# Sorting edges into buckets: 16-bit one-hots with the tiles innermost, weights in three bf16 parts, and another order of each engine's work

## The diff under test

The change acts on `sort_edges` and on the tables that `prepare` makes for it.

- The one-hots of bucket, row and column, the tables that they are compared with, and the edges' values become bf16, with the 14 tiles as the innermost dimension. One-hots and placed values are then read by TensorE and GpSimd with a step of 14 elements.
- The weight is cut into three bf16 parts. `place` does its product in bf16 with 80 columns for each tile where it was float32 with 48, and VectorE (`weights_of`) adds the three parts, where ScalarE copied the weight.
- Row and column are found from one number by rounding, without integer operations. The sum over earlier equal edges in a set goes into the same reduction as the rank.
- A slot is counted row by row over all 16 columns, so the four lists of a set are interleaved: consecutive lines of a bucket come from different lists.
- GpSimd does `picked` of the next set at the beginning of its turn and waits for VectorE's bucket one-hot of the set after it; before, it lay between the second and the third scatter. VectorE makes that one-hot at the beginning of its turn, and `starts_of` and the twins at its end. TensorE fetches each list sooner.

```diff
-ROUND = 8388608.0
+ROUND = 12582912.0
+PARTS = 5
...
-        self.hi = sb("hi", [P, s.set_cols])
-        self.values = sb("values", [P, s.set_cols, 3])
+        self.hi = sb("hi", [P, s.set_cols], BF16)
+        self.values = sb("values", [P, PARTS, s.set_cols], BF16)
...
+            dve.tensor_copy(sorting.values[:, 0, :], srel).then_inc(finished, 1)
+
+            dve.wait_ge(set_weights_loaded, 16)
+            left = sweight[:]
+            for k in range(2, PARTS):
+                dve.tensor_copy(sorting.values[:, k, :], left).then_inc(part_ready, 1)
+                if k < PARTS - 1:
+                    dve.wait_ge(part_ready, 2 * k - 3)
+                    dve.tensor_tensor(rest[:, k - 2], left, sorting.values[:, k, :], ALU.subtract).then_inc(part_ready, 1)
+                    left = rest[:, k - 2]
+                    dve.wait_ge(part_ready, 2 * k - 2)
+            dve.wait_ge(part_ready, 2 * (PARTS - 2) - 1)
...
+        bucket_of = sb("a_bucket_of", [P, B, TILES], BF16)
...
+        row = sb("a_row", [P, TILES], BF16)
+        row_hot = sb("a_row_hot", [P, P, TILES], BF16)
...
+        sent = sb("a_sent", [P, PARTS, SLOTS, TILES], BF16)
...
+                if not isinstance(m, int) or 0 < m < s.sets - 1:
+                    pool.wait_ge(hot_ready, m + 2)
                 passed(pool, kept)
-                pool.tensor_tensor(picked[:], hot[:, u], own_rank[:, u, :].unsqueeze(1).to_broadcast([P, TILES, B]),
+                pool.tensor_tensor(picked[:, :, 0:B], hot[:, u].rearrange("p b t -> p t b"),
+                                   own_rank[:, u, :].unsqueeze(1).to_broadcast([P, TILES, B]),
                                    ALU.mult).then_inc(picked_ready, 1)
...
-            pool.iota(place_of[:], pattern=[[1, LISTS * P]], base=0, channel_multiplier=0,
...
-            pool.iota(line_of[:], pattern=[[P, LISTS]], base=0, channel_multiplier=1,
+            pool.iota(col_at[:], pattern=[[1, SLOTS], [0, TILES]], base=0, channel_multiplier=0,
+                      allow_small_or_imprecise_dtypes=True).then_inc(made, 1)
+            pool.iota(place_of[:].rearrange("p (g l) -> p g l", g=LISTS), pattern=[[1, LISTS], [LISTS, P]], base=0,
+                      channel_multiplier=0, allow_small_or_imprecise_dtypes=True).then_inc(made, 1)
+            pool.iota(line_of[:], pattern=[[1, LISTS]], base=0, channel_multiplier=LISTS,
                       allow_small_or_imprecise_dtypes=True).then_inc(made, 1)
...
-            pick(1, 1)
 
             def one(n, q, turn):
+                if has(n + 1):
+                    pick(n + 1, (q + 1) % 2)
                 pool.wait_ge(target_ready, n + 1)
...
-                    if g == 2 and has(n + 2):
-                        pick(n + 2, q % 2)
...
-                    done = pe.matmul(ps_count[:, 0:B], ident[:], hot[:, u, t, :], start=t == 0, stop=t == TILES - 1)
+                    done = pe.matmul(ps_count[:, 0:B], ident[:], hot[:, u, :, t], start=t == 0, stop=t == TILES - 1)
...
-                pe.wait_ge(weight_ready, m + 1)
+                if not isinstance(m, int) or m > 0:
+                    pe.wait_ge(weight_ready, m)
+                    pe.wait_ge(low_ready, m)
                 pe.wait_ge(sent_ready, m + 1)
                 pe.wait_ge(row_hot_ready, m + 1)
                 for t in range(TILES):
-                    done = pe.matmul(ps_sent[:, 0:3 * SLOTS], row_hot[:, t, :], sent[:, t].rearrange("p v c -> p (v c)"),
+                    done = pe.matmul(ps_sent[:, 0:PARTS * SLOTS], row_hot[:, :, t], sent[:, :, :, t].rearrange("p v c -> p (v c)"),
...
             def one(n, q, turn):
+                if has(n + 1):
+                    lines_of(n + 1)
+                spread(n, q % 2, 0)
+                spread(n, q % 2, 1)
+                fetch(n, q, 0, turn)
+                spread(n, q % 2, 2)
+                fetch(n, q, 1, turn)
+                spread(n, q % 2, 3)
                 if has(n + 2):
                     count(n + 2, q % 2)
-                spread(n, q % 2, 0)
-                spread(n, q % 2, 1)
-                if has(n + 1):
-                    lines_of(n + 1)
-                spread(n, q % 2, 2)
-                fetch(n, q, 0, turn)
+                fetch(n, q, 2, turn)
                 if has(n + 2):
                     ranks(n + 2)
-                spread(n, q % 2, 3)
-                for g in range(1, LISTS):
-                    fetch(n, q, g, turn)
+                fetch(n, q, 3, turn)
                 if has(n + 2):
                     starts_of(n + 2)
                 if has(n + 1):
                     place(n + 1)
...
-                act.activation(weight[:, q % 2, :], ps_sent[:, 2 * SLOTS:3 * SLOTS], ACT.Copy).then_inc(weight_ready, 1)
...
             def one(n, q, turn):
+                keep_rows(n, q, 0)
+                keep_rows(n, q, 1)
                 if has(n + 2):
                     keep_counts(n + 2)
-                keep_rows(n, q)
+                keep_rows(n, q, 2)
+                keep_rows(n, q, 3)
...
-                dve.tensor_tensor(sooner_twin[:], twin[:], sooner[:], ALU.mult).then_inc(sooner_ready, 1)
-                dve.wait_ge(sooner_ready, m + 1)
-                dve.reduce_sum(twins[:], sooner_twin[:], AX.X).then_inc(twins_ready, 1)
+                if not isinstance(m, int) or m > 0:
+                    dve.wait_ge(place_ready, m)
+                dve.tensor_tensor(picked[:, :, B:B + TILES], twin[:], sooner[:], ALU.mult).then_inc(sooner_ready, 1)
...
             def buckets_of(m, u):
...
-                    dve.wait_ge(picked_ready, m)
+                    dve.wait_ge(picked_ready, m - 1)
                 at = sorting.hi[:, bass.ds(m * TILES, TILES)]
-                dve.tensor_tensor(hot[:, u], bucket_of[:].unsqueeze(1).to_broadcast([P, TILES, B]),
-                                  at.unsqueeze(2).to_broadcast([P, TILES, B]), ALU.is_equal).then_inc(hot_ready, 1)
+                dve.tensor_tensor(hot[:, u], bucket_of[:], at.unsqueeze(1).to_broadcast([P, B, TILES]),
+                                  ALU.is_equal).then_inc(hot_ready, 1)
 
             def ranks_of(m):
-                dve.wait_ge(picked_ready, m + 2)
-                dve.reduce_sum(rank[:], picked[:], AX.X).then_inc(rank_ready, 1)
-
-            def slots_of(m):
-                dve.wait_ge(twins_ready, m + 1)
-                dve.wait_ge(rank_ready, m + 1)
-                dve.tensor_tensor(slot[:], rank[:], twins[:], ALU.add).then_inc(slot_ready, 1)
+                dve.wait_ge(picked_ready, m + 1)
+                dve.wait_ge(sooner_ready, m + 1)
+                dve.reduce_sum(place[:], picked[:], AX.X).then_inc(place_ready, 1)
 
             def parts_of(m):
-                dve.wait_ge(slot_ready, m + 1)
-                dve.tensor_scalar(row[:], slot[:], 2, P - 1, ALU.logical_shift_right, ALU.bitwise_and).then_inc(row_ready, 1)
-                dve.tensor_scalar(list_at[:], slot[:], 9, 2, ALU.logical_shift_right, ALU.logical_shift_left).then_inc(parts_ready, 1)
-                dve.tensor_single_scalar(run_at[:], slot[:], RUN - 1, ALU.bitwise_and).then_inc(parts_ready, 1)
-                dve.wait_ge(parts_ready, m * 2 + 2)
-                dve.tensor_tensor(col[:], list_at[:], run_at[:], ALU.bitwise_or).then_inc(col_ready, 1)
+                dve.wait_ge(place_ready, m + 1)
+                dve.tensor_scalar(row[:], place[:], ROUND, ROUND, ALU.add, ALU.subtract).then_inc(row_ready, 1)
+                dve.wait_ge(row_ready, m + 1)
+                dve.tensor_tensor(col[:], place[:], row[:], ALU.subtract).then_inc(col_ready, 1)
 
             def places_of(m):
-                dve.wait_ge(row_ready, m + 1)
                 dve.wait_ge(placed, m + 1)
-                dve.tensor_tensor(row_hot[:], row_of[:].unsqueeze(1).to_broadcast([P, TILES, P]),
-                                  row[:].unsqueeze(2).to_broadcast([P, TILES, P]), ALU.is_equal).then_inc(row_hot_ready, 1)
+                dve.tensor_tensor(row_hot[:], row_of[:], row[:].unsqueeze(1).to_broadcast([P, P, TILES]),
+                                  ALU.is_equal).then_inc(row_hot_ready, 1)
                 dve.wait_ge(col_ready, m + 1)
-                dve.tensor_tensor(col_hot[:], col_of[:].unsqueeze(1).to_broadcast([P, TILES, SLOTS]),
-                                  col[:].unsqueeze(2).to_broadcast([P, TILES, SLOTS]), ALU.is_equal).then_inc(col_hot_ready, 1)
+                dve.tensor_tensor(col_hot[:], col_of[:], col[:].unsqueeze(1).to_broadcast([P, SLOTS, TILES]),
+                                  ALU.is_equal).then_inc(col_hot_ready, 1)
                 dve.wait_ge(col_hot_ready, m + 1)
-                dve.tensor_tensor(sent[:], col_hot[:].unsqueeze(2).to_broadcast([P, TILES, 3, SLOTS]),
-                                  sorting.values[:, bass.ds(m * TILES, TILES), :].unsqueeze(3).to_broadcast([P, TILES, 3, SLOTS]),
+                dve.tensor_tensor(sent[:], col_hot[:].unsqueeze(1).to_broadcast([P, PARTS, SLOTS, TILES]),
```

(127 more changed lines are left out.)

3 lines of the change are left out of this document (removed).

## The program it belongs to

```python
gathered = edge_weight[:, None] * x[dst]
ax = jax.ops.segment_sum(gathered, src, num_segments=12500)
x = _layernorm(x + ax @ W + b)
...
u = segment_sum(x[src], dst) + segment_sum(edge_attr, dst)
out = relu(u @ W1 + b1) @ W2 + b2 + x
x = _layernorm(x + _layernorm(out) * gamma + beta)
```

## The kernel as it stood

| | |
|---|---|
| time, median of 3 runs | 4569.42 us (4566.81 to 4570.34) |
| the profiled execution: its own time | 4560.92 us |
| the profiled execution: span in the trace | 4559.1 us |
| busy over the span | PE 3458.8 us (76%), VectorE (DVE) 2885.4 (63%), GpSimd (POOL) 2782.7 (61%), ScalarE (ACT) 980.0 (21%) |
| mean granted TensorE clock | 0.827 of full speed |

### Its profile

One profiled execution on the slowest core, in us unless ns is written; L12 is line 12 of the kernel. 1 busy time (PEld: TensorE's weight loads), 2 busy tenths in 40 slices (PEclk: granted clock), 3 DMA queues, 4 the chain that ended last, 5 costly groups with the idle time before them and its releaser, 6 DMA issues. The chain is left out here.

```text
span 4559.1 us, 83919 instructions
## 1 busy us (share of the span) xinstructions
PE 3458.8 (76%) x25402; PEld 3283.7 (72%) x25402; DVE 2885.4 (63%) x6546; ACT 980.0 (21%) x3750; POOL 2782.7 (61%) x2390
## 2 busy tenths in 40 slices
PE   1888888888888888799996666766666666666666
PEld 1888888888888888699995566666666666666665
DVE  3999999999999999677775244344334334434333
ACT  0333333333333333222220011111111111111111
POOL 1566666656565666421115777777777777777775
PEclk9888887888788888799998688788777787888887
DMA  8122222222222222388883333333333333333332
GB/s 289 72 76 78 78 76 75 76 75 76 75 78 76 77 76 75 138 284 285 283 283 123 103 110 106 108 109 106 110 107 106 110 107 107 110 106 106 110 106 82
DMA packets 209635, 539.58 MB, mean 118 GB/s; under 512 B 46204, under 2 KB 99708, under 8 KB 197053
## 3 DMA queue, kind: packets, MB, share of 16 engines
q1 hardware_dynamic: 62063, 254.46, 16.6%
q0 software_dynamic: 91328, 237.87, 16.3%
q10 hardware_dynamic: 56206, 46.80, 3.2%
HBM read 370.48 MB, written 168.47 MB: 118 GB/s over the span
## 5 line engine op out<-in xcount | busy, mean ns | idle before, releaser
L1256 POOL DMA_INDIRECT r_rows<-x_rows,r_index x1664 | 1582.4, 951 | 529.2 <-issue 482.7
L1274 PE MATMUL r_ps_sum<-r_hot,r_rows 128*128 128x128 f32 x3328 | 613.5, 341 | 669.7 <-DMA r_rows<-x_rows,r_index 669.0
L702 POOL DMA_INDIRECT lines<-a_rows,a_target x476 | 684.8, 1439 | 639.6 <-ACT a_rows L844 570.7
L1274 PEld LDWEIGHTS r_ps_sum<-r_hot,r_rows 128*128 128x128 f32 x3328 | 523.5, 240 | 747.2 <-DMA r_rows<-x_rows,r_index 745.3
L1354 DVE TENSOR_TENSOR ut<-ut,r_ps_sum 128x128 f32 x208 | 60.1, 289 | 1124.1 <-PE r_ps_sum L1274 1124.1
L773 PE MATMUL a_ps_rows<-a_window,a_at_hot 128*128 128x128 f32 x3808 | 694.1, 350 | 23.9 <-ACT a_rows L844 22.8
L844 ACT ACTIVATE a_rows<-a_ps_rows,a_weight 128x128 f32<-128x128 f32 x1904 | 531.7, 373 | 772.5 <-PE a_ps_rows L773 770.8
L773 PEld LDWEIGHTS a_ps_rows<-a_window,a_at_hot 128*128 128x128 f32 x3808 | 640.6, 258 | 42.0 <-ACT a_rows L844 37.9
L1271 PE MATMUL r_ps_sum<-r_hot,r_attr 128*128 128x128 f32 x3328 | 596.4, 339 | 22.6 <-DVE r_hot L1338 22.1
L1271 PEld LDWEIGHTS r_ps_sum<-r_hot,r_attr 128*128 128x128 f32 x3328 | 555.2, 252 | 34.6 <-DVE r_hot L1338 22.4
L1077 PE MATMUL b_ps_ax<-b_hot,b_part 128*128 128x128 f32 x3920 | 462.6, 278 | 32.8 <-DVE b_hot L1132 30.9
(11 more groups left out here) (161 smaller groups left out, 3864.9 us busy)
## 6 DMA issues: line engine op xcount, KB each, us to landing
b_part<-lines SPq DMA_DIRECT2D x98, 1320.0 KB, 6.2
r_attr<-edge_attr_dram SPq DMA_DIRECT2D x207, 512.0 KB, 3.5
r_rows<-x_rows,r_index POOLq DMA_INDIRECT x1664, 2.5
lines<-empty_line ACTq DMA_DIRECT2D x6, 4224.0 KB, 32.6
a_window<-x_dram SPq DMA_DIRECT2D x119, 64.0 KB, 1.9
lines<-a_rows,a_target POOLq DMA_INDIRECT x476, 3.0
b_xin<-x_dram ACTq DMA_DIRECT2D x97, 64.0 KB, 3.4
x_rows<-x_sb ACTq DMA_DIRECT2D x97, 64.0 KB
```

Of the source, the lines that this page charges most:

```text
L702: pool.indirect_dma_start(lines, bass.IndirectOffsetOnAxis(target[:, q, g:g + 1], 0), rows[:, q, g, :], None)\
L1256: pool.indirect_dma_start(rows[:, q, t, :], None, x1_rows, bass.IndirectOffsetOnAxis(index[:, q, t:t + 1], 0)).then_inc(rows_gathered[q], 16)
L1274: done = pe.matmul(ps_sum[u][:, 0:WIN], rows[:, 2 * u + h, t, :], hot[:, 2 * u + h, t, :], start=False, stop=h == 1 and t == HALF - 1)
```

## Measured

The kernel needs nearly the same time, 0.43% more.

The changed kernel takes 4586.17 us (median of 6 runs, 4582.06 to 4587.96) against 4566.75 us (6 runs): ratio 1.0043, 95% interval 1.0032 to 1.0053. It is slower by 0.43%, where 7% less had been forecast. The profiled execution took 4587.28 us, its span is 4585.2 us.

A forecast was written before the change was run, and what follows sets the result against it. VectorE led at 13.7 of 15.0 us a set, TensorE close behind; after the change a closed chain with waits was to give 12.1 us. 2.9 x 119 = 345 us less, 4225; predicted 4230 us, between 4130 and 4370.

The forecast's parts named there:

- VectorE's part: Sorting sets: VectorE's 13.7 us of work a set falls by 1.9, 2.0 and 1.0 to about 10 us.
- The small operation that took 2.06 us: VectorE's add of 99x1 elements to fill, sitting out GpSimd's pick; the new order saves about 1.9 us a set.
- the half that was assumed: VectorE's bucket and row one-hots, 2.04 and 2.03 us, cost half with operands of half the bytes: -2.0 us a set.
- The step that failed: TensorE's placement, 3.3 us a set in float32, takes 1.1 in bf16; TensorE then needs about 10.7 us.
- The closed chain: Sorting sets: placement, copy, weights, one-hot, pick, reduction, last list, one-hots, placement again; 12.1 us a set with VectorE's waits.
- The strongest rival in the prediction: GpSimd's stepped pick takes twice 3.5 us, one-hots save nothing: chain some 16 us, time about 4690; slower given 0.05.

## Looking back

### Why the prediction was wrong

The main cause: with the tiles innermost, TensorE reads the one-hots and the placed values with a step of 14 elements of 2 bytes, and these reads are slow: its count took 2.66 us a set instead of 0.92, and its placement 2.26 where 1.1 had been forecast. Made contiguous in both, with no other instruction changed, the kernel took 4228.2 us instead of 4586.2. That run works on other elements, but as far as was tried this is not the reason: with the stepped reads kept and the one-hots of places left nearly empty the kernel took 4587.9 us, and with real values in a layout that TensorE reads contiguously the count took 0.94 us and the placement 0.82. So the layout takes back 358 us, and the rest of the change saves some 339. In the layouts tried the two could not be had together: with real values and only the bucket one-hot turned back the kernel took 4454.9 us, with all one-hots and placed values turned back 4484.9.

- VectorE's part came out, though its sum was wrong as written: 1.9, 2.0 and 1.0 us off 13.7 leave 8.8, where it said about 10; 9.5 were measured. The small operation that took 2.06 us beside GpSimd's pick takes 0.15. The bucket and row one-hots went from 2.04 and 2.03 us to 0.87 and 1.08, about the half that was assumed; 0.46 of the first is time that it lost beside the pick, since alone it took 1.58. The halving depends on the layout, not on 16 bits alone: with the tiles outermost, where one operand repeats its element along the innermost dimension, they cost 1.59 and 2.02 in bf16 too. The Trainium skill, "VectorE: DVE Perf Modes", section "What auto-detection actually checks", has the engine take one of its doubled modes, 2×_1P, if every tensor is 16-bit with a step of plus or minus 1; the four numbers here agree.
- The step that failed is TensorE's: the placement, 3.3 us in float32, was put at 1.1 in bf16 with half the instructions, so that "TensorE then needs about 10.7". The placement took 2.26 us. The count does not appear in the sum at all, because neither its size nor its type changes; it went from 0.92 to 2.66 us. TensorE is busy for 13.6 us a set and, with 1.6 us of idle time in turns with VectorE, sets the 15.2. With both reads contiguous it is busy for 10.1 us. That the step was noticed at the pick on GpSimd and not at the two products on TensorE, which read with the same step, is the mistake.
- The Trainium skill, "Advanced Engine Details and Errata", section "SBUF Cachelines", says that memory is read in lines of 16 bytes and that a different line for every access costs a penalty. A step of 14 bf16 elements is 28 bytes. The trace agrees, and adds a size: at the same granted clock of 1.00 the count takes 3.4 times as long (2.65 against 0.79 us).
- The closed chain was right in its number and not in its path. Placement, weights, one-hot, pick, reduction, one-hots, placement were put at 12.1 us a set, of which VectorE was to wait about 1 for the pick and about 1 for the placement; with TensorE's reads contiguous the set takes 12.3. But there VectorE waits 0.3 us for the pick and 0.2 behind the placement, and 1.8 us, which the forecast did not name, for the places of the third list, which TensorE spreads only after a first fetch of 2.07 us at a granted clock of 0.50. And with the bucket one-hot read contiguously the pick became 1.06 us shorter without any gain for the set. That 4228 lies so close to the 4230 forecast is in part luck.
- The strongest rival in the prediction, a pick that takes twice as long because of the step of 14, named the right property on the wrong engine. The step lengthens the pick from 2.70 us, its time in the kernel before where nothing delays it and in the new order where it reads contiguously, to 3.76; the 3.5 us that the prediction starts from hold such delays. That rival's sum was wrong too: 3.5 for the pick and the 2.0 that the one-hots would not save, on top of 12.1, make 17.6 us, not some 16.
- A smaller point: the stage of sorting became 39 us longer, the kernel only some 19 to 26. The last stage is about 10 us shorter, with 944 ns for a gather's issue instead of 951; nothing in it was changed, and why is open.

### What to carry to other kernels

A layout has as many readers as the tile has consumers: before turning a tile so that the engine that writes it runs faster, list each engine that reads it and price its new step, above all the streamed operand of a matrix product. Compare groups by their busy time per repetition, since the mean duration of overlapping products hides a threefold slowdown. And where the busiest engine is relieved, the one just behind it (here 12.9 of 15.0 us) needs a sum of its own that includes the operations the change seems not to touch.

### What the runs showed of the hardware

- In a row of 14, bf16 products with 98 columns take 0.79 us where the streamed operand is contiguous and the granted clock is 1.00, and 1.33 us at a clock of 0.50 (both in the kernel before; 0.92 is their mean over the stretch). With a step of 28 bytes they take 2.65 us, 189 ns each, at 1.00, and hardly more where the clock is 0.50 at their start, so there the read and not the clock sets their time (a stretch of the kernel after, and the count that begins in it):

```profile
1030.00:1031.00 1.00, 1.00 (x9) 0.86 (x8) 0.96 (x2) 0.81 (x4) 0.91 (x1) 0.50 0.00 0
1030.37 2.67 PE L732 MATMUL a_ps_count<-a_hot,a_ident 128*128 128x98 bf16 x14
```

- A step of 28 bytes in the weights is milder: the placement, streamed operand contiguous, goes from 0.66 to 1.02 us.
- GpSimd's product of 1372 elements takes 2.70 us with contiguous reads and 3.76 with the step, a factor of 1.4, in the same order of work.
- TensorE's two clock levels (1.2 and 2.4 GHz) show inside every set. In the kernel after, the same eight fetch products take 2.07 us at a granted clock of 0.50 and 1.07 us later in the set at 1.00, so the 0.78 of that stage is a mean of both. The idle time of 0.49 us right before the slow fetch is not where the clock fell: from 1008 to 1010 us, before that gap, it was already 0.50 with the engine busy throughout. The mean did not follow the amount of work alone: 0.74 with the count alone made contiguous (the set fell by 1.35 us where the count fell by 1.7), 0.84 with the placement alone (2.1 where the placement fell by 1.6). What sets it there was not tried.
